# The last token tile's projection first on TensorE, and its heads' reciprocal roots by ScalarE's square root and VectorE's reciprocal instead of GpSimd pows

## The edit

On TensorE the K projection of tile 7 now goes ahead of slots 260 to 310 (the rest of tile 6's V projection); tile 6's K transposes move behind tile 7's Q projection into another PSUM bank, and tile 7's V projection behind them. Tile 6's K row is squared and summed as a whole row (`square_row`, `sum_row`), with one pow for its 16 heads. Tile 7's two rows get their factors by `ACT.Sqrt` and `reciprocal`; its rows and its values have memory of their own (`qk_last`, `v_last`), and its token factor too (`rms_last`). Small first activations (`first_root`, `first_exp`) stand ahead of the first square root and the first exponential. A memset of `v_last` is added in slot 234 of GpSimd.

```diff
+        GAINS_AT, DIAG_ZERO_AT, V_ZERO_AT = [54, 55], [...], 234
@@ TensorE
-            for slot in range(INST, INST + LASTS):
+            for slot in range(INST, INST + 4):
                 background(slot)
-
-            project(LAST + 1, 2 * PRODUCTS, 2 * (PRODUCTS + C))
+            project(LAST + 1, 2 * PRODUCTS, 2 * (PRODUCTS + 2 * C))
             pe.wait_ge(x1_row_ready, 2 * LAST)
             pe.wait_ge(x1_sq_summed, 1)
             pe.matmul(ps_sumsq[LAST], x1_sq_sum[:, :], ones[:, 0:1], ...)
-            project(LAST + 1, 2 * (PRODUCTS + C), 4 * PRODUCTS)
+            project(LAST + 1, 2 * (PRODUCTS + 2 * C), 4 * PRODUCTS)
+            for slot in range(INST + 4, INST + LASTS):
+                background(slot)
             project(LAST + 1, 0, 2 * PRODUCTS)
             turn(LAST, range(C))
+            pe.wait_ge(input_ready, 2 * INST + 2)
+            turn_qk(LAST - 1, 1, range(G), psum[:, 0, :])
             project(LAST + 1, 4 * PRODUCTS, 6 * PRODUCTS)
             turn_qk(LAST, 1, range(G), ps_qkv[1])
             turn_qk(LAST, 0, range(G // 2), ps_qkv[0])
-            pe.wait_ge(KT_ready, 2 * TILES)
-            turn_qk(LAST, 0, range(G // 2, G), ps_qkv[1])
+            pe.wait_ge(x1_ready, T)
+            turn_qk(LAST, 0, range(G // 2, G), psum[:, 1, :])
@@ ScalarE
-            for slot in range(INST, INST + LASTS):
-                background(slot)
+            def square_row(tile, part):
+                ...
+                act.activation(qk_sq[...], rows_of(tile)[0][:, part * N:(part + 1) * N],
+                               ACT.Square).then_inc(qk_sq_ready, 1)
+            def root(part):
+                ...
+                act.activation(head_eps[:, h], head_sum[:, h], ACT.Sqrt, bias=eps_col[:, 0:1]).then_inc(head_eps_ready, 2)
+            square_row(LAST - 1, 1)
+            keep_qk(LAST - 1, 0, ps_qkv[0], range(2))
+            act.activation(first_root[:, :], ones[:, 0:1], ACT.Sqrt)
+            square_row(LAST, 1)
+            for e in range(2):
+                keep_v(LAST - 1, e)
+            root(1)
+            square_row(LAST, 0)
+            keep_qk(LAST - 1, 1, psum[:, 0, :], range(2))
+            root(0)
+            act.activation(first_exp[:, :], minus_half[:, :], ACT.Exp)
             for half in range(2):
                 copy_x1_row(LAST, slice(half * PIECE, (half + 1) * PIECE), 1)
             keep_qk(LAST, 1, ps_qkv[1], range(2))
@@
             def copy_PT(i):
+                if i == 0:
+                    act.wait_ge(v_stored, 32 * TILES)
@@ VectorE (x1_sq_sum now behind the four xg_lo)
+                sum_row(LAST - 1, 1, 1)
                 mean_square(LAST)
...
+                scale_row(1)
+                sum_row(LAST, 1, 2)
+                norm_heads(LAST - 1, 1)
+                invert_root(1)
+                norm_heads(LAST, 1)
+                scale_row(0)
+                sum_row(LAST, 0, 3)
+                invert_root(0)
+                norm_heads(LAST, 0)
                 for e in range(2):
                     ...                       # values of tile 7, into v_last
                 spread_KT(0)
-                norm_heads(0)
@@ GpSimd
-            for slot in range(INST, INST + LASTS):
+            for slot in range(INST, INST + 4):
                 background(slot)
             root(LAST)
-            for k, part in enumerate((1, 0)):
-                head_roots(4 * LAST + 2 * k, part * HEADS, HEADS, 2)
+            head_roots(4 * LAST - 2, HEADS, HEADS, 2)
+            for e in range(2):
+                add_v(LAST - 1, e)
```

More of the change, by code:

```diff
@@ L154, in fhn_attention_program @@
         first_tanh = sb("first_tanh", [P, 1])
+        first_root = sb("first_root", [P, 1])
+        first_exp = sb("first_exp", [P, 1])
+        eps_col = sb("eps_col", [P, 1])
         bias_col = sb("bias_col", [P, C])
@@ L209, in fhn_attention_program @@
         rms_col = sb("rms_col", [P, 1])
+        rms_last = sb("rms_last", [P, 1])
         xg = sb("xg", [P, C, P])
@@ L234, in fhn_attention_program @@
         probs = staged_emb[:, 4 * N:6 * N].rearrange("p (h k) -> p h k", h=HEADS)
+        qk_last = staged_emb[:, 4 * N:6 * N]
+        v_last = staged_emb[:, 0:2 * N].rearrange("p (e n) -> p e n", e=2)
         y_row = [staged_emb[:, (6 + k) * N:(7 + k) * N] for k in range(2)]
@@ L261, in fhn_attention_program @@
         wout_hi_ready, wout_lo_ready = sem("wout_hi_ready"), sem("wout_lo_ready")
+        eps_col_ready = sem("eps_col_ready")
         gqk_ready, gqk_step = sem("gqk_ready"), sem("gqk_step")
@@ L331, in at, with rows_of @@
             return [(tile, slot - SLOTS * (tile + 1)) for tile in range(LAST) if 0 <= slot - SLOTS * (tile + 1) < LASTS]
+        def rows_of(tile):
+            return (qk_last, v_last) if tile == LAST else (qk_row, v_row)
         def x1_flat(tile):
@@ L378, in fhn_attention_program @@
         WQKV_AT, WOUT_AT = 9, [65, 77, 81, 83, 93, 97, 109, 113]
-        GAINS_AT, DIAG_ZERO_AT = [54, 55], [[177, 181, 185, 189], [209, 213, 217, 221]]
+        GAINS_AT, DIAG_ZERO_AT, V_ZERO_AT = [54, 55], [[177, 181, 185, 189], [209, 213, 217, 221]], 234
         WQKV_LO_AT = [11 + k for k in range(len(QKV_PIECES))]
@@ L414, in _ @@
                 for e in range(2):
-                    sp.dma_start(v_scratch[:, e, steps, :].rearrange("b t n -> t b n"), v_row[:, e, :]).then_inc(v_stored, 16)
+                    sp.dma_start(v_scratch[:, e, steps, :].rearrange("b t n -> t b n"), rows_of(tile)[1][:, e, :]).then_inc(v_stored, 16)
             x1_tok = x1_scratch.rearrange("(i b) t n -> i (b t) n", b=2)
@@ L466, in background @@
                     for part, slots in ((0, QT_AT), (1, KT_AT)):
-                        if tile >= 0 and i in slots:
+                        if tile >= 0 and i in slots and not (tile == LAST - 1 and part):
                             turn_qk(tile, part, [g for g in range(G) if slots[g] == i], ps_qkv[2 * part])
@@ L495, in turn_qk @@
                         pe.wait_ge(qk_normed, 4 * tile + 2 * (1 - part) + 2)
-                    mm = pe.transpose(bank[:, g * P:(g + 1) * P], qk_row[:, part * N + g * P:part * N + (g + 1) * P], ident[:, :])
+                    mm = pe.transpose(bank[:, g * P:(g + 1) * P], rows_of(tile)[0][:, part * N + g * P:part * N + (g + 1) * P], ident[:, :])
                     if g % 2:
@@ L526, in project @@
                             pe.wait_ge(v_scaled, 2 * tile)
-                            pe.wait_ge(KT_ready, 2 * tile)
+                            if tile < LAST:
+                                pe.wait_ge(KT_ready, 2 * tile)
                         if part == 1 and 0 <= tile < LAST:
@@ L732, in background, with keep_v @@
                     if i in V_COPY_AT:
[L733 to L739, removed]
+                        keep_v(tile, V_COPY_AT.index(i))
+            def keep_v(tile, e):
+                act.wait_ge(qkv_done, 3 * (tile + 1) + 3)
+                act.wait_ge(zeros_ready, 1)
+                if tile:
+                    act.wait_ge(v_stored, 32 * tile)
+                act.activation(one_in_two(v_row[:, e, :], e), one_in_two(ps_qkv[2], e),
+                               ACT.Copy, scale=rms_col[:, 0:1]).then_inc(v_scaled, 1)
             def sum_head(tile, head):
@@ L848, in spread_KT @@
                 if i == 0:
-                    act.wait_ge(zeros_ready, 1 + 2 * G)
+                    act.wait_ge(zeros_ready, 2 + 2 * G)
                     act.wait_ge(KT_ready, 2 * TILES)
@@ L862, in _ @@
                 split_xg(LAST, c, 1)
-            for slot in range(INST, INST + LASTS):
-                background(slot)
-            act.wait_ge(qk_sum_ready, 2 * HEADS * LAST)
-            for k, part in enumerate((1, 0)):
[L867 to L871, removed]
+            def square_row(tile, part):
+                act.wait_ge(qk_row_ready, 4 * tile + (4 if tile < LAST else 4 - 2 * part))
+                act.activation(qk_sq[:, :, :].rearrange("p k n -> p (k n)"), rows_of(tile)[0][:, part * N:(part + 1) * N],
+                               ACT.Square).then_inc(qk_sq_ready, 1)
+            def root(part):
+                h = slice(part * HEADS, (part + 1) * HEADS)
+                act.wait_ge(qk_sum_ready, 2 * HEADS * LAST + HEADS * (2 - part))
+                act.wait_ge(head_rms_ready, 4 * LAST)
+                act.activation(head_eps[:, h], head_sum[:, h], ACT.Sqrt, bias=eps_col[:, 0:1]).then_inc(head_eps_ready, 2)
+            act.wait_ge(qk_sum_ready, 2 * HEADS * LAST - HEADS)
+            square_row(LAST - 1, 1)
+            keep_qk(LAST - 1, 0, ps_qkv[0], range(2))
+            act.wait_ge(eps_col_ready, 1)
+            act.wait_ge(ones_ready, 1)
+            act.activation(first_root[:, :], ones[:, 0:1], ACT.Sqrt)
+            act.wait_ge(qk_sum_ready, 2 * HEADS * LAST)
+            square_row(LAST, 1)
+            for e in range(2):
+                keep_v(LAST - 1, e)
+            root(1)
+            act.wait_ge(qk_sum_ready, 2 * HEADS * LAST + HEADS)
```

(55 more changed lines are left out.)

## What the kernel has to compute

```python
def _derivative(q, p, drive, coupling, bias):
    i_couple = tanh(q) @ coupling.T
    dq = q - q ** 3 / 3.0 - p + drive + i_couple + bias
    dp = EPSILON * (q + ALPHA - BETA * p)
    return (dq, dp)
# 64 steps of _rk4_step, q and p clipped to +-20; the trace of q is added to x
x = x + scan(cond, cond, x, coupling, bias)            # x: (128, 64, 512)

scale, shift = split(cond @ W_emb + b_emb)
xn = _rms_norm(x, g_norm) * (1.0 + scale) + shift
q, k, v = heads(xn @ W_qkv)                            # 16 heads of 32
q = _rms_norm(q, g_q)                                  # q / sqrt(mean(q*q) + 1e-6) * g
k = _rms_norm(k, g_k)
attn = softmax(q @ k.T * 32 ** -0.5)
o = attn @ v
x = x + o + o @ W_out
```

## Baseline

| | |
|---|---|
| time, median of 3 runs | 484.2 us (484.1 to 484.21) |
| the profiled execution, its own time | 484.49 us |
| its span on the slowest core (core 7) | 483.0 us |
| spans of the 8 cores | 479.4 to 483.0 us |
| mean granted TensorE clock of the cores | 0.676 to 0.986 |
| busy: TensorE, VectorE, ScalarE, GpSimd | 91%, 88%, 67%, 62% |
| last `x_tile` write of the scan ends | 383.93 us |
| first score matmul of the attention starts | 411.90 us |

### Its profile

How to read it: one execution, slowest core, us unless ns; L and a number is a source line. 1 busy time by engine, 2 the same in 40 slices (tenths; PEclk the granted TensorE clock), 3 DMA queues, 4 the chain that set the end, 5 groups by cost and what they waited for, 6 DMA issues and landing times.

```text
span 483.0 us, 22590 instructions; the slowest of 8 cores (479.4 to 483.0 us)
## 1 busy us (share of the span) xinstructions
PE 439.9 (91%) x6496; PEld 338.4 (70%) x6496; DVE 423.9 (88%) x2637; ACT 324.3 (67%) x1723; POOL 301.5 (62%) x634
## 2 busy tenths in 40 slices
PE   0498999999999999999999999999999956799995
PEld 0497778777777777677777767776777735467773
DVE  2898999999999999999999999999999904799961
ACT  1457675687878877786878687768767733465641
POOL 2438875367787678867666877777776655032443
PEclk9999999999995555555555555555555579799998
DMA  7980000000020002000200010010002002424541
GB/s 196 327 266 5 3 4 3 18 11 4 4 60 12 3 4 69 3 4 3 70 2 4 17 55 5 2 60 12 4 3 69 3 24 69 150 75 145 141 146 65
DMA packets 10411, 25.60 MB, mean 53 GB/s; under 512 B 1712, under 2 KB 1712, under 8 KB 9904
## 3 DMA queue, kind: packets, MB, share of 16 engines
q1 hardware_dynamic: 9712, 23.60, 15.5%
q10 hardware_dynamic: 576, 0.56, 0.6%
HBM read 15.77 MB, written 8.39 MB: 50 GB/s over the span
## 4 chain that ended last, share of the span: by engine, by line
PE 49%; DVE 24%; issue 11%; ACT 9%; POOL 3%; DMA 2%; ACTq 0%; POOLq 0%; DVEq 0%; SPq 0%
PE psum L544 16%; PE psum L532 15%; DVE psum L1051 6%; PE psum L650 5%; DVE tanh_delta L1074 4%; DVE stage_out L1032 4%; ACT qk_sq L750 4%; PE psum L607 3%; PE psum L459 2%; DVE known L1085 2%; POOL head_rms L1336 2%; PE psum L551 2%; PE psum L496 2%; DMA coup_f<-coup_T 2%; ACT tanh_f L814 1%
## 5 line engine op out<-in xcount | busy, mean ns | idle before, releaser
L544 PE MATMUL psum<-tanh_delta,coup_hi 128*128 128x16 f16 x4096 | 151.3, 175 | 5.0 <-DVE tanh_delta L1074 3.2
L544 PEld LDWEIGHTS psum<-tanh_delta,coup_hi 128*128 128x128 f16 x4096 | 129.6, 104 | 14.7 <-DVE tanh_delta L1074 6.3
L814 ACT ACTIVATE tanh_f<-stage_out 128x32 f32<-128x32 f32 x384 | 73.5, 229 | 67.0 <-DVE stage_out L1032 65.0
L544 PEld LDWEIGHTS psum<-tanh_moved,coup_lo 128*128 128x128 f16 x1000 | 61.2, 126 | 71.7 <-issue 62.7
L1032 DVE TENSOR_TENSOR stage_out<-psum,known 128x32 f32<-128x32 f32 x512 | 86.3, 191 | 6.0 <-PE psum L544 1.7
L1326 POOL TENSOR_TENSOR pd_part<-p_part,drive 128x64 f32<-128x64 f32 x192 | 59.7, 325 | 48.9 <-ACT p_part L800 48.7
L544 PE MATMUL psum<-tanh_moved,coup_lo 128*128 128x16 f16 x1000 | 77.7, 188 | 1.0 <-DVE stage_out L1032 0.4
L532 PE MATMUL psum<-wqkv_lo,xg_hi 128*128 128x512 f32 (+1 forms) x114 | 75.4, 690 | 0.0
L532 PE MATMUL psum<-wqkv_hi,xg_lo 128*128 128x512 f32 (+1 forms) x125 | 73.2, 634 | 0.0
L532 PE MATMUL psum<-wqkv_hi,xg_hi 128*128 128x512 f32 (+1 forms) x132 | 73.0, 619 | 0.0
L1051 DVE SCALAR_TENSOR_TENSOR psum<-stage_out,psum 128x64 f32<-128x64 f32 x320 | 71.4, 223 | 0.8 <-DVE stage_out L1032 0.5
(11 more groups left out here) (147 smaller groups left out, 923.7 us busy)
## 6 DMA issues: line engine op xcount, KB each, us to landing
v_scratch<-v_row SPq DMA_DIRECT2D x16, 256.0 KB
x_all<-v_scratch SPq DMA_DIRECT2D x8, 512.0 KB, 4.0
wqkv_f<-w_qkv SPq DMA_DIRECT2D x1, 3072.0 KB, 25.5
x_all<-x_T SPq DMA_DIRECT2D x4, 512.0 KB, 26.8
wemb_f<-w_emb SPq DMA_DIRECT2D x1, 2048.0 KB, 14.8
x_scratch<-x_row SPq DMA_DIRECT2D x8, 256.0 KB
x_in<-x_scratch SPq DMA_DIRECT2D x8, 256.0 KB, 4.3
out<-wemb_f SPq DMA_DIRECT2D x8, 256.0 KB, 4.2
```

What stands on the lines that cost most here:

```text
L544: mm = pe.matmul(ps_chunk(chunk), w[:, k, chunk * P:(chunk + 1) * P], x[:, k, :], start=(anew and k == 0 and chunk % 2 == 0), stop=(k == C ...
L814: act.activation(tanh_of(n)[:, half], stage_in(n)[:, half], ACT.Tanh, scale=to_q[s]).then_inc(tanh_f32_ready, 1)
```

## Timing with the edit

Change in run time: -1.5%.

| | before | after |
|---|---|---|
| time, median of 4 runs | 484.2 us (484.1 to 484.53) | 476.47 us (476.25 to 478.07) |
| ratio | | 0.9846, 95% interval 0.9824 to 0.9869 |
| profiled execution, its own time | 484.49 us | 476.27 us |
| span of the slowest core | 483.0 us (core 7) | 474.7 us (core 5) |
| slowest core: last `x_tile` write ends | 383.93 us | 383.86 us |

The change makes the kernel 7.7 us faster. The scan ends at the same time as before, the scores start 9.67 us earlier on the slowest core, and 1.4 us of that are gone again at the end of the span (483.0 - 411.90 = 71.1 us before, 474.7 - 402.23 = 72.5 us after). This loss is one of the slowest core: by the medians of the eight cores (next table) the scores come 8.8 us earlier and the end 9.0 us.

The account below looks back on a forecast made before the run. The prediction took the 28 us between scan and scores, which nothing overlaps, as the bound. Scores 8.6 us earlier, attention unchanged, gave 484.2 - 8.6 = 475.6 us, range 472.6 to 479.0.

Parts of the forecast that it names:

- The main cause: TensorE after the scan: tile 7's K matmuls start once their operands are split, near 385.7 us, 8 us earlier.
- The pows: GpSimd after the scan: two pows, the second 3.13 us, hold tile 7's transposes.
- two serial pieces: Between scan and scores, 28 us: TensorE idle for tile 6's K-head pow chain, then two GpSimd pows holding tile 7's transposes.
- The clock: TensorE after the scan: four matmuls priced at 1.09 us; the attention's first steps may gain some tenths from a higher clock.
- the dense stretch: TensorE from near 385.7 us: 42 matmuls of tile 7's K, Q, V and tile 6's remaining V, with transposes to 399.2.
- Scores at 403.3 us: First score matmuls: near 402.5 us, plus a microsecond for stalls gives 403.3 us, 8.6 us earlier.
- allowance of a microsecond for stalls: Before the scores: a microsecond added for stalls between engines that now follow each other closely, moving 402.5 to 403.3 us.
- The second table load: ScalarE, behind the last root: a new 1.28 us load, reaching the K copy at about the same moment as TensorE.
- The first load: ScalarE: the first of two new table loads of 1.28 us falls into a wait.
- The values from DRAM: Attention: values return after a store only 6 to 7 us earlier; may hold the first V product about as much.
- The sum: Whole kernel: 484.2 us less 8.6 us from earlier scores gives 475.6 us, the attention itself unchanged.
- The strongest way to the other side: TensorE's dense stretch stays at the lower clock, 42 matmuls take 21.6 us, time about 485.5 us; slower was given 0.03.

## Afterwards

### Why the prediction held, and where it missed

**The main cause.** The prediction said that tile 7's projection would start 8 us earlier, since it no longer waits for the norm of tile 6's K heads. This held, and it is what made the kernel faster. TensorE started it at 385.43 instead of 393.74 us and was busy for 9.56 instead of 3.98 of the ten microseconds behind the scan. Tile 6's K heads were ready no sooner (393.46 us, before 393.27 us): TensorE no longer stood behind them. With the new order and all that goes along with it, but the pows kept, the kernel took 477.62 us against 484.05: 6.4 of the 7.7 us. That kernel also squares tile 6's K row as a whole instead of head by head; what this alone would give in the old order was not measured. The prediction put all of TensorE's idle time down to the pow chain of these heads; by the profile the first stall, 3.65 us, ended with ScalarE's copies of tile 6's values, and the second, 2.38 us, with the heads.

**The pows.** The prediction named the two pows on GpSimd, the second of 3.13 us, as one of two serial pieces, but gave no split between the pieces. The replacement alone, in the old order, took 483.48 us against 484.05, within the measurement's interval of no change. On top of the new order it goes with the rest, 477.62 to 476.47 us by the medians, whose intervals overlap, and with scores 1.33 us earlier. A pow of 2.93 us became 0.31 us of square root and 0.25 us of reciprocal, but in the old order TensorE worked on Q and V until 405.2 us, so that the first pow (402.19 to 405.12 us) ran beside it, and with the replacement the new table load stood ahead of K's copy, which began 24.26 us behind the scan instead of 22.86.

**The clock.** The prediction took the dense stretch to run at the higher clock, which it did on the slowest core: the granted clock was 0.95 from 384 to 394 us and 1.00 from 394 to 402 us. On the eight cores the first four matmuls of tile 7 took 1.10 to 1.75 us, before 2.06 us on each. But it spoke of the 8 us as waiting alone. The run of the old order with 21 useless matmuls in TensorE's idle time took 481.85 us against 484.05: 2.2 us of what the old order cost were the matmuls at 1.2 GHz after the idle time, not the wait. How much of the new order's own gain is clock was not measured apart from this.

**Scores at 403.3 us.** They started at 402.23 on the slowest core, 9.67 instead of 8.6 us earlier. That this came so close is in part luck, as two terms were off in opposite directions. The prediction priced 42 matmuls of 512 columns at 1.09 us for four, 11.4 us, and with transposes 13.5 us, to 399.2 us. Yet 1.09 us is how long a record of four lasts, and such groups overlap: they start 0.94 us apart in the kernel before too (399.02, 399.96), which makes 9.9 us. The last of the 42 ended at 397.14 us, after 11.7 us. From there to the scores it took 5.1 us, where the prediction had 4.1 with its allowance of a microsecond for stalls.

**The second table load.** The prediction let ScalarE reach K's copy at about the same moment as TensorE's transposes. This step missed: the transposes ended at 397.58 and the copy began at 399.36, 1.8 us later. The first load did fall into a wait, as it said. The second cost the scores 0.8 us by the medians of the cores: without it ahead of the copy the scores waited for VectorE, whose writes of the values and its half of the spreading came next. The time did not fall, since the load costs as much elsewhere: without the small exponential, and with values early in both, the kernel took 475.06 against 475.09 us, and the first real exponential began 22.19 against 22.15 us behind the scan in the kernel without it and the changed kernel.

**The values from DRAM.** The prediction said that the store moves forward by only 6 to 7 us and may hold the first product with V, and put nothing of it into the sum. The store was issued at 400.20 instead of 406.77 us, 6.6 us earlier, and the load behind it 5.8 us earlier. It did hold the product: TensorE waited 2.36 us on the slowest core where it had waited 1.37, and the product then ran at the lower clock, 1.75 instead of 1.15 us. With the first two pairs' values read early from another tensor the kernel took 475.09 us: the term left out is about 1.4 us.

**The sum.** On the slowest core the scores won 9.67 us and the values took 1.4 back, 8.3 us of span, where 8.6 was forecast for the first and nothing for the second. The medians of time are 7.7 us apart, since the profiled execution was above the median before and below it after. So 476.47 stands beside 475.6 by terms that cancel in part.

**The strongest way to the other side**, the lower clock through the whole dense stretch, did not happen: TensorE's idle time behind the scan, after which the clock had been low, was what the change filled.

### What to carry to other kernels

When a serial stretch has an engine that waits for the end of older work, put the new work that is ready ahead of it in that engine's order; this, with the whole-row squares that went along with it, was worth 6.4 us here, the cheaper instructions alone 0.6 us, within the measurement's uncertainty. When a stretch is priced from records of grouped matmuls, take the distance from start to start (0.94 us here), not the length of one (1.09 us). Idle time of TensorE was paid twice here, once as the wait and once in the half-rate matmuls behind it (2.2 us), and the second part can be found by filling the gap with useless matmuls. After such a change look for the chain that had slack before and has none now, here the way of the values through DRAM (1.4 us), and on each core, since only the slowest counts.

### What the runs showed of the hardware

- A load of ScalarE's table that is left to the first exponential starts only after the waits of that exponential: ScalarE was idle for 2.48 us and then took 1.28 us for the load. With a small activation put ahead the load came there, at 397.42 instead of behind that wait.
- The mean granted clock of a core did not set its time: in the kernel after, cores 1 and 2 had mean clocks of 0.679 and 0.995 and spans of 471.0 us both; core 6 had 0.995 and 474.3 us.
- GpSimd's pow to -0.5 took 0.56 us for one element per partition, 1.66 us for 8 and 2.93 to 3.13 us for 16, while ScalarE's square root took 0.31 us and VectorE's reciprocal 0.25 us for 16.
